# Second attention stage: the value products of two successive steps sent as one batch

**Profile.** The page is one execution under the profiler, slowest core; times in us unless marked ns, Lnnn a source line. Parts: engine busy times, 40 slices in busy tenths (PEclk is TensorE's granted clock), DMA queues, the critical chain, the costliest instruction groups (busy, mean ns, idle before and its releaser), DMA issues. The chain is left out here.

```text
span 2389.0 us, 34867 instructions
## 1 busy us (share of the span) xinstructions
PE 2063.0 (86%) x12892; PEld 1051.1 (44%) x12892; DVE 1337.1 (56%) x2078; ACT 1217.5 (51%) x1716; POOL 590.6 (25%) x351
## 2 busy tenths in 40 slices
PE   7799999999996299996599999999999626999980
PEld 5222322322224299994223333333332425888870
DVE  6588888888884121216588878878773320111116
ACT  3499899898892011113237767767667211222220
POOL 2466666566661200004400000000000031000005
PEclk9899999999996599998769999999999767999995
DMA  8510000000000488887300000000000016888863
GB/s 250 184 70 12 19 8 18 12 19 8 18 1 1 164 306 315 314 292 187 104 4 15 8 14 8 15 8 14 8 2 1 8 48 223 299 291 293 298 207 106
DMA packets 159359, 249.17 MB, mean 104 GB/s; under 512 B 21374, under 2 KB 129446, under 8 KB 153094
## 3 DMA queue, kind: packets, MB, share of 16 engines
q1 hardware_dynamic: 151958, 232.49, 28.6%
q0 software_dynamic: 4608, 12.59, 1.7%
q10 hardware_dynamic: 2672, 2.49, 0.3%
HBM read 208.33 MB, written 38.67 MB: 103 GB/s over the span
## 5 line engine op out<-in xcount | busy, mean ns | idle before, releaser
L990 DVE TENSOR_SCALAR arena<-psum 128x1024 f32<-128x1024 f32 x416 | 492.8, 1220 | 118.2 <-PE psum L954 118.2
L1285 ACT ACTIVATE arena<-psum 128x512 f32<-128x512 f32 x832 | 435.2, 602 | 231.5 <-PE psum L1193 230.9
L1220 DVE TENSOR_REDUCE arena<-psum 128x1 f32<-128x802 f32 (+1 forms) x512 | 481.6, 986 | 126.3 <-PE psum L1163 124.6
L855 POOL TENSOR_TENSOR arena<-arena 128x2048 f32<-128x2048 f32 x112 | 402.7, 3602 | 228.7 <-DVE arena L990 228.7
L906 PE MATMUL psum<-arena 128*32 128x512 f32 x3328 | 400.4, 597 | 2.7 <-ACT arena L1021 2.5
L1021 ACT ACTIVATE arena<-arena 128x2048 f32<-128x2048 f32 x208 | 383.7, 1896 | 1.0 <-POOL arena L855 1.0
L1635 PE MATMUL psum<-arena 128*128 128x128 f32 x2816 | 333.1, 278 | 12.8 <-DMA arena<-in_w 10.6
L1635 PEld LDWEIGHTS psum<-arena 128*128 128x128 f32 x2816 | 325.1, 194 | 27.7 <-DMA arena<-in_w 14.0
L1163 PE MATMUL psum<-arena 99*128 99x512 bf16 (+2 forms) x1024 | 274.7, 352 | 31.2 <-DVE arena L1220 16.0
L1193 PE MATMUL psum<-arena 102*128 102x512 bf16 x832 | 268.2, 386 | 5.0 <-ACT arena L1285 3.1
L1701 ACT ACTIVATE arena<-psum,arena 128x128 f32<-128x128 f32 x320 | 87.3, 383 | 292.7 <-DMA arena<-in_w 202.1
(11 more groups left out here) (161 smaller groups left out, 1302.3 us busy)
## 6 DMA issues: line engine op xcount, KB each, us to landing
arena<-in_w SPq DMA_DIRECT2D x104, 1024.0 KB, 5.3
arena<-in_w SPq DMA_DIRECT2D x24, 2048.0 KB, 7.5
arena<-q_parts SPq DMA_DIRECT2D x192, 64.0 KB, 2.2
arena<-k_parts SPq DMA_DIRECT2D x24, 416.0 KB, 8.0
sorted_in<-xnT SPq DMA_DIRECT2D x16, 512.0 KB, 8.0
arena<-sorted_in SPq DMA_DIRECT2D x64, 128.0 KB, 3.9
sorted_out<-arena SPq DMA_DIRECT2D x64, 128.0 KB, 2.5
q_parts<-arena SPq DMA_DIRECT2D x24, 256.0 KB, 2.2
```

What stands on the lines that cost most here:

```text
L855: pool.tensor_tensor(unit(ering, place(c, v, NE)), p, p, ALU.mult).then_inc(squared_pool, 1)
L990: dve.tensor_scalar(unit(pring, place(c, v, NN))[:, 2 * QC * (i % 2):2 * QC * (i % 2 + 1)], pair(i), 1.0, 1.0, ALU.add, ALU.max).then_inc( ...
L1220: dve.tensor_reduce(mx2[:, m // 2, m % 2:m % 2 + 1], slot[k][:, 0:hi - lo], AX.X, ALU.max).then_inc(mread, 1)
L1285: act.activation(ring[:, i % NW, :], b.bank[i % NS1][:, :], ACT.Exp).then_inc(exped, 1)
```

**Old kernel.**

- time, median of 3 runs: 2390.53 us (2390.22 to 2391.66)
- the profiled execution: 2391.16 us, its span 2389.0 us
- PE (TensorE) busy over the span: 2063.0 us (86%)
- DVE (VectorE) busy: 1337.1 us (56%)
- ACT (ScalarE) busy: 1217.5 us (51%)
- value products of both attentions, L710: 1664 records, 222.5 us busy, 607 ns each
- exponentials of the second attention, L1285: 832 records, 435.2 us busy, 602 ns each; idle before them 231.5 us
- scores, L1193: 832 records, 268.2 us busy, 386 ns each
- maximum halves, L1163 (products) and L1220 (reduces): 274.7 us and 481.6 us busy; a reduce 986 ns

**Computes.**

```python
qm = _split_heads(q @ Wq.T + bq)
km = _split_heads(k @ Wk.T + bk)
vm = _split_heads(v @ Wv.T + bv)
scores = jnp.einsum('bnlh,bnph->bnlp', qm, km) / np.sqrt(HEAD_DIM).astype(np.float32)
scores = jnp.where(mask, scores, MASK_FILL)
attn = jax.nn.softmax(scores, axis=-1)
out = jnp.einsum('bnlp,bnph->bnlh', attn, vm)
```

**Change tried.** The value products are no longer sent at the head of every step. Within a group they go out for steps 0 and 1 at step 3, for 2 and 3 at step 5, and so on to 8 and 9 at step 11; those of 10 and 11 at step 0 of the next group, and that of 12 at its step 1. A group has seven batches in place of 13. The items are laid out by how many value products a step sends: in most groups three items with two (positions 0, 2, 4), three with one (0, 2, 4), and two with none (2, 4), where position 4 lies behind the step's last score; in groups with finishes three, four and four. The ring, the number of score banks and slots, and every product are as before.

```diff
 AHEAD = 8
 LAG_TURN = 3
-LAG_V = 2
 FIN_AT = 9
-SPOTS = {2: (0, 2), 3: (0, 2, 4), 4: (0, 1, 2, 4)}
+
+def values_at(step):
+
+    g, s = divmod(step, KT)
+    here = [] if g == 0 else {0: [KT - 3, KT - 2], 1: [KT - 1]}.get(s, [])
+    if here:
+        return [(g - 1) * KT + k for k in here]
+    if s >= 3 and s % 2 == 1:
+        return [g * KT + s - 3, g * KT + s - 2]
+    return []
+
+
+SPOTS = {"many": {2: (0, 2, 4), 1: (0, 1, 2, 4), 0: (1, 2, 3, 4)}, "few": {2: (0, 2, 4), 1: (0, 2, 4), 0: (2, 4)}}
...
+        spots = SPOTS["many" if g % G == 0 and g else "few"]
         for p in range(KT):
-            here = mine[len(mine) * p // KT:len(mine) * (p + 1) // KT]
-            spots = SPOTS.get(len(here), range(5))
-            steps[g * KT + p] = list(zip(spots, here))
+            here = spots[len(values_at(g * KT + p)) if g or p > 1 else 2 - p]
+            steps[g * KT + p] = list(zip(here, mine))
+            del mine[:len(here)]
+        assert not mine
     return steps
...
             for v in range(STEPS):
-                if v >= LAG_V:
-                    values(v - LAG_V)
+                for done in values_at(v):
+                    values(done)
                 for j in range(HG + 1):
...
-            for v in range(STEPS - LAG_V, STEPS):
+            for v in values_at(STEPS) + values_at(STEPS + 1):
                 values(v)
...
             for v in range(STEPS):
-                if v % KT == LAG_V - 1 and v >= KT:
+                if v % KT == 1 and v >= KT:
                     sums_out(v // KT - 1)
```

**Estimate beforehand.** It took TensorE to bound the second attention, with ScalarE's release of score banks setting the merged pair: 6.0 against 5.82 us, about 0.19 us more, 18 us over 96 pairs. Forecast 2407 us, range 2378 to 2420 us.

**After the run.** Slower: a run takes 0.62% more time than it did.

The changed kernel takes 2405.32 us (median of 4 runs, 2404.27 to 2407.76) against 2390.53 us: a ratio of 1.0062, 95% interval 1.0045 to 1.0080. It is slower by 14.8 us. Its profiled execution has a span of 2403.9 us against 2389.0 us.

A forecast was written before the change was run, and what follows sets the result against it.

The forecast's parts named there:

- Slower, by about 16 us: Whole kernel: forecast slower, 2407 us, range 2378 to 2420 us; chances slower 0.72, the same 0.08, faster 0.20.
- the sum in the prediction: Second attention: about 0.19 us more for a pair, and 96 merged pairs give 18 us.
- TensorE's 90% and more of busy time there hid waits on ScalarE: Second attention: TensorE's slices at nine tenths or more, yet each step's fourth score waits for a bank released by ScalarE.
- What a merge saves: Value-product batches on TensorE: 0.2 to 0.26 us saved for each of 96 merged pairs, up to 25 us in all.
- A pair at 6.0 us: Two steps of the second attention with a double batch: 6.0 us against 5.82 us before.
- The chain that the prediction added up: From batch start: batch 1.87 us, half 0.35, 0.42 to exponential, four at 0.52, 0.66 to bank, score 0.21, half 0.43.
- the 2.07 us of a run of four: ScalarE's four exponentials in a step before the change, taken as 0.52 us apart.
- 0.93 us between VectorE's reduces: Second attention: spacing taken for VectorE's five maximum reduces in a pair of steps.
- 96 pairs of the same price: Second attention: each of 96 merged pairs costs about 0.19 us more, 18 us in all.
- A pair of the last group, without halves: Last group of the second attention: should lose somewhat more than other pairs; no size given.
- VectorE's five reduces fit in the pair: Pair of steps in the second attention: five reduces near 0.93 us apart fit in the 6.0 us.

**Why the prediction was right.**

The main cause: batching two steps' value products saves TensorE about 0.24 us a pair of steps, but ScalarE and VectorE, which have to empty PSUM before TensorE may go on, stand idle for longer around the doubled batch, and TensorE waits for them behind it. An ordinary pair loses 0.32 us in new waits, with ScalarE setting the pace, and gains 0.24 us (5.82 to 5.90 us). The pair around the turn of the maxima loses far more, on VectorE: 6.67 us, where the same two steps with single batches take 5.81 us. The whole kernel goes from 2390.5 to 2405.3 us. With the exponentials and the maximum reduces of the second attention halved in both kernels, the same change takes it from 2349.2 to 2332.6 us.

- **Slower, by about 16 us: right.** The forecast was 2407 us, the measured time 2405.3 us, all of the difference in the second attention (634.9 to 650.7 us). That the size came so near is in part luck, as the next points show; the sum in the prediction gives 2390.5 + 18 = 2408.5 us, and the step from there to 2407 us has no working.
- **That TensorE's 90% and more of busy time there hid waits on ScalarE: right.** In a step before the change the fourth score's load waited for the first exponential. After it, score loads waited for an exponential 413 times in place of 187. The busy time of the scores rose from 268.2 to 290.7 us with no score added, so their busy time holds waits as well as work.
- **What a merge saves, put at 0.2 to 0.26 us: right.** With both emptying engines lightened, where no score waits, a pair took 5.66 us with single batches and 5.42 us with a double one. The double batch itself is 0.14 us shorter than two (1.86 against 2.00 us); the rest is one switch into it less (0.31 us from a score to a batch against 0.22 us from a score to a half). The Trainium skill, "TensorEngine Tiling (Array Packing)", Key Properties, says that changing the tiling mode drains TensorE; the trace agrees in direction, as each batch goes from full-width products to products of 32 output columns and back, and it gives about 0.24 us for one such return trip here.
- **A pair at 6.0 us: a term that was mis-sized.** It is 5.90 us. The chain that the prediction added up was the right one, and each link can be read off the changed kernel's pair: 1.86 for the batch, 0.35 for the half, 0.42 to the first exponential, four exponentials, 0.68 to the load of the eighth score, 0.23 for it and 0.43 for the half behind it. Four exponentials take 1.93 us there, not 2.08 us. The prediction divided the 2.07 us of a run of four by four, but a run holds three spacings and one full duration: (2.07 - 0.60) / 3 = 0.49 us. Its 0.93 us between VectorE's reduces has the same slip: (2.79 - 0.99) / 2 = 0.90 us.
- **96 pairs of the same price: wrong, and it made up for that.** A plain pair costs 0.08 us, not 0.19 us; 96 of them would be 7.7 us and not 18 us. Ten ordinary groups cost 0.80 us each, 8.0 us; three groups with finishes 1.0 us each; the first and the last two groups the remaining 4.8 us. A pair of the last group, without halves, costs 0.41 us, as the prediction said that it would cost more. So the total came out near because one term was too large and others, put at nothing, were missing.
- **That VectorE's five reduces fit in the pair: true of a plain pair as it is, and false at the turn.** In a plain pair they fit because ScalarE is slower still: with the exponentials halved, the pair ended at 5.70 us and not at 5.42 us, held by the slots. At the turn VectorE also has to make the maxima ready, and there the double batch costs 0.86 us a group (5.81 to 6.67 us), the largest single loss, which the prediction put at nothing; with the reduces halved the pair takes 5.71 us. In an ordinary group halving the reduces takes the loss from 0.80 to 0.56 us, halving the exponentials to 0.45 us, and halving both turns it into a gain of 0.87 us. Neither engine is the cause alone.
- **The layout of the items** had no part in the loss as a sum, but it shifts where the loss lies. With single batches and the new layout the kernel took 2390.1 us (0.9989 of before), yet an ordinary group fell from 38.44 to 38.00 us and a group with finishes rose from 46.75 to 47.98 us. So under the same layout the double batch costs an ordinary group 1.24 us (38.00 to 39.24 us) and a group with finishes nothing (47.98 to 47.74 us): what those lose came with the layout, and it is VectorE's, for with halved reduces they take 43.88 us against 43.98 us, while with halved exponentials they still lose 1.1 us. With double batches and the old layout the kernel took 2435.1 us, since two halves then stood side by side and the second waited for its slot. The prediction didn't price any of this; under the double batches the new layout saves about 25 us of the second attention (676.0 to 650.7 us).

What an ordinary group loses can thus be added up, against single batches in the same layout: 0.86 us in the pair around the turn, and 0.08 us each in four other pairs and in the three steps at the group's border, together 1.26 us for a measured 1.24 us. What stays open: why the new layout costs the groups with finishes 1.2 us, and how the loss of the first and the last two groups divides.

The Trainium skill, "TensorEngine Tiling (Array Packing)", PSUM Bottleneck, warns that tiling speeds up TensorE but not the emptying of PSUM, which may become the bottleneck. These traces show a related case, in which the banks that are waited for hold full-width scores and not tiled products: ScalarE is busy for only half of the span, and yet its run of eight exponentials, 0.48 us apart, holds back the last scores of a pair.

**What to carry to other kernels.**

Before work of one kind is gathered into a longer batch on the engine that bounds a kernel, count what its consumers do meanwhile: with three banks of scores in flight and a batch of 1.86 us, ScalarE was dry for 1.87 us and then set the pace for the rest of the pair. Cost the chain "batch, first new product, its consumer, consumer by consumer until the last bank comes free" beside the engine's own sum of work, and take the longer. Do it for the irregular steps as well: here the pair around the turn lost 0.86 us and a plain pair 0.08 us. When the saving of a batch is the question, lighten the consumers in both kernels: if the sign turns round, the work was saved and the waits for the consumers ate it. Whether more banks or slots would keep the saving was not run here.

**What the runs showed of the hardware.**

- Entering and leaving a batch of four 32-column products among full-width products costs TensorE about 0.24 us (pairs of 5.66 against 5.42 us with light consumers), with a granted clock of 1.00, the upper level of 2.4 GHz, in the stretches read (1480 to 1488 us and 1479 to 1487 us). From a score to a batch it took 0.31 us, from a score to the next full-width product 0.22 us.
- An exponential of 512 columns out of PSUM to fp32 comes every 0.48 to 0.49 us in a run, one of 256 columns every 0.28 us where its score is ready. (The run of eight in 3.00 us above has wider spacings, because ScalarE waits for scores inside it.) Half the columns took more than half the time.
- A reduce of 400 columns out of PSUM takes 0.57 us, one of 800 columns 0.98 to 0.99 us; in a run the latter start every 0.90 us.
